# Twelve more gate products of the second experts made in the second recurrence, eleven of them kept in DRAM and fetched back

### Which function is being tuned?

```python
def step(state, inp):                          # second recurrence
    decay = jnp.exp(dt_t[..., None] * a)
    state = decay * state + dt_t[..., None] * b_t[:, None, :] * u_t[..., None]
    y_t = jnp.sum(state * c_t[:, None, :], axis=-1) + D_param * u_t
...
hg = jnp.einsum('bsd,eid->bsei', x, w_gate)    # second experts
hu = jnp.einsum('bsd,eid->bsei', x, w_up)
h = jax.nn.silu(hg) * hu
ye = jnp.einsum('bsei,edi->bsed', h, w_down)
y = jnp.einsum('bsed,bse->bsd', ye, combine).astype(x.dtype)
...
y = y + jnp.einsum('bsi,di->bsd', jax.nn.silu(g) * u, shared_down_w)
```

### What was edited?

Twelve more turns (4, 6, 8, 10, 12, 14, 16, 17, 19, 21, 23, 25) have their gate product made in the recurrence, at twelve more of its last 32 steps, in the same bank 5. Turn 12 is copied to a tile of weights that are no longer used. The other eleven are copied to one of two staging tiles, also in such weights, and stored to DRAM from there three steps later on SyncE's queue; a copy waits until the last store out of its staging tile has landed. In the turns the eleven are fetched back on the same queue: turns 4 and 6 to the staging tiles after the last store, each other one to the tile of an early gate that has been used (`BACK_IN`). The silu of such a turn waits for the fetch.

```diff
-EARLY_AT = {32: 1, 33: 3, 35: 5, 36: 7, 42: 9, 43: 11, 47: 13, 48: 18, 49: 20, 51: 15, 52: 22, 58: 24, 59: 26, 60: 28, 62: 30, 63: 32}
+EARLY_AT = {32: 1, 33: 3, 35: 5, 36: 7, 37: 6, 40: 4, 41: 10, 42: 9, 43: 11, 45: 8, 46: 17, 47: 13, 48: 18, 49: 20, 50: 14, 51: 15, 52: 22, 53: 16, 54: 12,
+            55: 19, 56: 21, 57: 23, 58: 24, 59: 26, 60: 28, 61: 25, 62: 30, 63: 32}
...
-GAM_SLOT = {3: 0, 10: 1, 15: 2}
+GAM_SLOT = {7: 0, 22: 1, 32: 2}
+KEPT = (6, 4, 10, 8, 17, 14, 16, 19, 21, 23, 25)
+KEEP_AT = {q + 3: m for q, m in EARLY_AT.items() if m in KEPT}
+BACK_IN = {4: "staging0", 6: "staging1", 8: 1, 10: 3, 14: 5, 16: 7, 17: 9, 19: 11, 21: 12, 23: 13, 25: 15}
...
+            def keep_gate(m):
+
+                k = KEPT.index(m)
+                sp.wait_ge(*expert("hg_copy{}", m))
+                sp.dma_start(gate_rows[k], STAGING[k % 2]).then_inc(gate_kept[k % 2], 16)
+
+            def gate_again(m):
+
+                k, other = KEPT.index(m), BACK_IN[m]
+                if m <= 6:
+                    for j in range(2):
+                        sp.wait_ge(gate_kept[j], 16 * ((len(KEPT) + 1 - j) // 2))
+                else:
+                    sp.wait_ge(*expert("hh{}", other))
+                sp.dma_start(GATED[m], gate_rows[k]).then_inc(gate_back[m], 16)
...
                 if q in RAW_AT:
                     raw_weights(RAW_AT[q])
+                if q in KEEP_AT:
+                    keep_gate(KEEP_AT[q])
...
+                    if (i, e) == (0, 3):
+                        for q in range(NQ, NQ + 3):
+                            if q in KEEP_AT:
+                                keep_gate(KEEP_AT[q])
+                        gate_again(4)
+                        gate_again(6)
                     weight_row(i, e)
+                    for m, other in BACK_IN.items():
+                        if m > 6 and i * E1 + e == other + W_SLOTS:
+                            gate_again(m)
...
             def gate_copy(m):
...
-                A(GATED[k], bank(5), ACT.Copy).then_inc(*done(f"hg_copy{e}", i))
+                if m in KEPT:
+                    k = KEPT.index(m)
+                    if k >= 2:
+                        act.wait_ge(gate_kept[k % 2], 16 * (k // 2))
+                A(STAGING[KEPT.index(m) % 2] if m in KEPT else GATED[m], bank(5), ACT.Copy).then_inc(*done(f"hg_copy{e}", i))
...
                 if q in EARLY:
-                    gate = GATED[EARLY.index(q)]
-                    act.wait_ge(*upto(f"hg_copy{e}", i))
+                    gate = GATED[q]
+                    if q in KEPT:
+                        act.wait_ge(gate_back[q], 16)
+                    else:
+                        act.wait_ge(*upto(f"hg_copy{e}", i))
                     A(gate, gate, ACT.Silu).then_inc(*done(f"silu{e}", i))
```

More of the change, by code:

```diff
@@ L449, in build @@
         c_loaded = [sem(f"c_loaded{k}") for k in range(C_RING)]
+        gate_rows = nc.dram_tensor("gate_products", (len(KEPT), P, N), f32, kind="Internal").ap()
+        gate_kept = [sem(f"gate_kept{k}") for k in range(2)]
+        gate_back = {m: sem(f"gate_back{m}") for m in KEPT}
         row_loaded = [sem(f"row_loaded{k}") for k in range(W_SLOTS)]
@@ L637, in build @@
         assert len(H_HI) == len(H_LO) == H_PARTS and len(HW) == H_RING
-        GATED = [chunk_of(DU, 0, 0), chunk_of(DU, 1, 0), chunk_of(DTG, 1, 0), chunk_of(DTG, 0, 0), chunk_of(DU, 0, 1), chunk_of(DU, 1, 1), chunk_of(DTG, 1, 1),
-                 ASIDE[:, 0:N], ASIDE[:, N:2 * N], HD[:, 0:N], chunk_of(DTG, 0, 1), TF[:, 0:N], chunk_of(DU, 0, 2), chunk_of(DU, 1, 2), chunk_of(DTG, 1, 2), chunk_of(DTG, 0, 2)]
-        assert len(GATED) == len(EARLY)
+        dead_at = wc_at["out"][0] - 3 * N
+        dead_weights = [wC[:, dead_at + k * N:dead_at + (k + 1) * N] for k in range(3)]
+        assert wc_at["diag"][0] + P <= dead_at
+        STAGING = dead_weights[1:]
+        GATED = {1: chunk_of(DU, 0, 0), 3: chunk_of(DU, 1, 0), 5: chunk_of(DTG, 1, 0), 7: chunk_of(DTG, 0, 0), 9: chunk_of(DU, 0, 1), 11: chunk_of(DU, 1, 1),
+                 13: chunk_of(DTG, 1, 1), 18: ASIDE[:, 0:N], 20: ASIDE[:, N:2 * N], 15: HD[:, 0:N], 22: chunk_of(DTG, 0, 1), 12: dead_weights[0], 24: TF[:, 0:N],
+                 26: chunk_of(DU, 0, 2), 28: chunk_of(DU, 1, 2), 30: chunk_of(DTG, 1, 2), 32: chunk_of(DTG, 0, 2)}
+        GATED.update({4: STAGING[0], 6: STAGING[1]})
+        GATED.update({m: GATED[other] for m, other in BACK_IN.items() if m > 6})
+        assert set(GATED) == set(EARLY) and set(BACK_IN) == set(KEPT)
         wd_part = lambda k: slice(k * WD_STEP, min((k + 1) * WD_STEP, WM))
@@ L1648, in gate_copy @@
                 i, e = divmod(m, E1 + 1)
-                k = EARLY.index(m)
                 act.wait_ge(*upto(f"hg{e}", i))
-                if k in GAM_SLOT:
-                    act.wait_ge(*upto("x_mamba", GAM_SLOT[k]))
-                A(GATED[k], bank(5), ACT.Copy).then_inc(*done(f"hg_copy{e}", i))
+                if m in GAM_SLOT:
+                    act.wait_ge(*upto("x_mamba", GAM_SLOT[m]))
+                if m in KEPT:
[3 more added lines that the diff above has]
+                A(STAGING[KEPT.index(m) % 2] if m in KEPT else GATED[m], bank(5), ACT.Copy).then_inc(*done(f"hg_copy{e}", i))
             for q in range(NQ):
@@ L2148, in _ @@
                     dve.wait_ge(*expert("h_lo{}", q - H_RING))
-                gate = GATED[EARLY.index(q)] if q in EARLY else SG[LATE.index(q) % 2]
+                gate = GATED[q] if q in EARLY else SG[LATE.index(q) % 2]
                 tt(bank(6 + k) if e < E1 else HW[q % H_RING], bank(6 + k), gate, ALU.mult).then_inc(*done(f"hh{e}", i))
```

### Where does the old version spend its time?

How to read it: one execution, slowest core, us unless ns; L and a number is a source line. 1 busy time by engine, 2 the same in 40 slices (tenths; PEclk the granted TensorE clock), 3 DMA queues, 4 the chain that set the end, 5 groups by cost and what they waited for, 6 DMA issues and landing times.

```text
span 634.7 us, 6680 instructions
## 1 busy us (share of the span) xinstructions
PE 552.9 (87%) x1866; PEld 309.6 (49%) x1866; DVE 519.2 (82%) x712; ACT 368.3 (58%) x620; POOL 399.2 (63%) x353
## 2 busy tenths in 40 slices
PE   6899988899899877987869778878887999999997
PEld 3333333476578432432323233334343677788885
DVE  1897987447879588999999999999995968866674
ACT  5853358776132699658656555655564577655553
POOL 1378874440000202599999999999974557766664
PEclk9999999898999999899979899899998999999999
DMA  7000005500210002222222333332323433545330
GB/s 262 0 2 1 1 1 205 217 0 2 67 68 1 1 3 72 100 66 82 69 66 91 98 97 97 116 95 69 98 69 117 128 108 116 168 115 147 107 116 17
DMA packets 23796, 51.59 MB, mean 81 GB/s; under 512 B 2896, under 2 KB 3184, under 8 KB 23248
## 3 DMA queue, kind: packets, MB, share of 16 engines
q1 hardware_dynamic: 23760, 51.17, 25.7%
HBM read 49.83 MB, written 1.33 MB: 81 GB/s over the span
## 4 chain that ended last, share of the span: by engine, by line
PE 45%; DVE 27%; ACT 10%; issue 9%; POOL 7%; DMA 1%; SPq 0%; DVEq 0%; POOLq 0%
PE ps L1185 20%; DVE arena L2082 10%; POOL arena L2162 6%; DVE arena L2057 5%; PE ps L1120 5%; DVE arena L1804 3%; PE ps L968 2%; PE ps L985 1%; DVE ps L1787 1%; PE ps L901 1%; PE ps L904 1%; PE ps L902 1%; PE ps L862 1%; PE ps L999 1%; PE ps L847 1%
## 5 line engine op out<-in xcount | busy, mean ns | idle before, releaser
L2162 POOL TENSOR_TENSOR arena<-arena 128x512 f32<-128x512 f32 x184 | 227.8, 1266 | 26.6 <-DVE arena L2082 15.1
L2082 DVE TENSOR_TENSOR_SCAN arena<-ps,carry,arena 128x512 f32<-128x512 f32 x128 | 157.6, 1282 | 0.0
L1619 ACT ACTIVATE ps<-arena,abase 128x512 f32<-128x512 f32 x128 | 88.3, 691 | 88.2 <-DVE arena L2082 88.2
L1120 PE MATMUL ps<-arena,core 128*128 128x512 f32 x256 | 129.7, 625 | 9.4 <-POOL arena L2162 8.7
L2318 POOL TENSOR_TENSOR h_lo<-arena,h_hi 128x512 fp32r<-128x512 f32 x68 | 88.4, 1302 | 56.3 <-ACT h_hi L1669 55.8
L1185 PE MATMUL ps<-x_parts,w_hi 128*128 128x512 f32 x272 | 106.3, 421 | 16.5 <-ACT arena L1653 14.3
L2057 DVE TENSOR_TENSOR arena<-ps,arena 128x1024 f32<-128x1024 f32 x64 | 77.7, 1216 | 2.8 <-PE ps L1225 2.6
L1120 PEld LDWEIGHTS ps<-arena,core 128*128 128x128 f32 x256 | 49.2, 199 | 58.9 <-POOL arena L2162 29.4
L2150 DVE TENSOR_TENSOR ps<-ps,arena 128x512 f32<-128x512 f32 x62 | 43.2, 696 | 38.7 <-PE ps L1185 32.2
L1185 PEld LDWEIGHTS ps<-x_parts,w_hi 128*128 128x128 f32 x272 | 51.5, 189 | 40.5 <-POOL arena L2162 12.1
L1683 ACT ACTIVATE arena<-ps 128x512 f32<-128x512 f32 x52 | 31.0, 596 | 41.2 <-PE ps L1185 41.1
(11 more groups left out here) (272 smaller groups left out, 1004.7 us busy)
## 6 DMA issues: line engine op xcount, KB each, us to landing
arena<-c_rows SPq DMA_DIRECT2D x64, 256.0 KB, 3.1
arena<-weight_rows SPq DMA_DIRECT2D x64, 256.0 KB, 3.3
arena<-in_wB SPq DMA_DIRECT2D x2, 2048.0 KB, 12.6
arena<-in_wD SPq DMA_DIRECT2D x8, 384.0 KB, 4.3
arena<-in_cstB SPq DMA_DIRECT2D x1, 1368.0 KB, 5.9
wC<-in_wC SPq DMA_DIRECT2D x1, 1056.0 KB, 16.9
x<-in_x SPq DMA_DIRECT2D x4, 256.0 KB, 5.2
arena<-slot_rows SPq DMA_DIRECT2D x4, 256.0 KB, 4.4
```

What stands on the lines that cost most here:

```text
L1120: mm(bank(c + 2 * (i % 2)), CORE_("eye"), PRC[:, (2 * q + c) % PR_RING, :], start=False, stop=(n == NS - 1)).then_inc(*done(f"y{n}_{c}", i))
L1619: A(bank(6 + c), ch(DTG[:, c, :], i), ACT.Exp, scale=ABASE[:, c * NS + n:c * NS + n + 1]).then_inc(*done(f"dec{n}_{c}", i))
L2082: nc.vector.tensor_tensor_scan(ST[:, k % ST_RING, :], bank(6 + c), DBU[:, (2 * q + c) % DBU_RING, :], CARRY[:, k:k + 1], ALU.mult, ALU.add ...
L2162: mul = lambda o, a, b: nc.gpsimd.tensor_tensor(o, a, b, ALU.mult)
```

### How long did it take before?

| | |
|---|---|
| median of 3 runs | 639.51 us (637.85 to 640.03) |
| the profiled execution: its own time / its span | 636.53 us / 634.7 us |
| granted TensorE clock, mean | 0.975 |
| busy over the span: PE / DVE / ACT / POOL | 87% / 82% / 58% / 63% |
| 400 to 440 us (recurrence), of 40 us: PE / DVE / ACT / POOL | 32.05 / 39.84 / 24.18 / 40.00 us |
| 560 to 600 us (turns), of 40 us: PE / DVE / ACT / POOL | 40.00 / 26.77 / 21.52 / 25.06 us |
| the two stages on the trace | first step's product (L2057) at 252.6 us, last at 477.0; first gate silu from a bank (L1683) at 483.6, last at 626.8 |

### Did it help?

Slower: a run takes 1.2% more time than it did.

The changed kernel takes 646.62 us (median of 5 runs, 644.84 to 650.54) against 639.51 us (5 runs, 637.85 to 642.48): a ratio of 1.0116, 95% interval 1.0075 to 1.0158. It is slower by some 7 us (1.1%), where 638.0 us was forecast.

What follows compares the result with a forecast made beforehand. It took TensorE to bound the experts' turns, with VectorE limiting what relief gains, and VectorE to bound the recurrence. A gain near 4 us less 2.5 us of friction gave -1.5 us, 638.0 us; range 633.5 to 642.

Steps and rivals of the forecast that it cites:

- The friction of the copies: In the recurrence: products sharing one bank wait for copies and delay the next spread; 3.4 us by share, 2.5 taken.
- thirteen new adjacent steps: In the recurrence: thirteen more adjacent steps with early products, at 0.26 us each, add 3.4 us; 2.5 taken.
- The strongest way to slower: In the recurrence: copies behind ScalarE's side work delay each next spread about 0.5 us, 6 us together, near 641.5; slower 0.23.
- The gain in the turns: After the recurrence: 8.4 us of TensorE work leaves the turns, but VectorE's need limits the gain to near 4 us.
- the 1.42 that the forecast took from their two durations: In gate-free turns: VectorE needs its two products, 0.72 + 0.70 = 1.42 us a turn, against TensorE's 1.40.
- the 0.7 us that were hoped for behind that step: Behind the output step after turn 22: perhaps 0.7 us more gained, besides at most 4.5 us ahead of it.
- Stores and fetches cost nothing: Stores and fetches of the early gate products: several turns of lead, so they should cost nothing.

### Why was the prediction wrong?

The forecast was 638.0 us, a gain of 4 us in the turns less 2.5 us of friction in the recurrence; measured were 646.6 us against 639.5.

- **The main cause: one product was put ahead of its input.** Turn 17's gate product is the first of the second chunk, and at step 46 of the recurrence the low part of that chunk's x isn't made yet; GpSimd finished it only at 425.76 us. TensorE works its instructions off in one order, so the spread of the next step (the matmul that hands VectorE its next row of B) stood behind the product for 5.1 us, and VectorE, which bounds the recurrence, lost 4.3 us there and 0.7 at the next step, where the matmuls ran 0.43 us apart instead of 0.23. With only this wait taken away (that product made from the first chunk's x) the kernel took 0.33% more than before instead of 1.16%, 5.3 us less; with turns 12 and 17 exchanged, 0.41% more. The forecast priced all new steps alike, at what the old ones had cost per wait, and never asked of each new product whether its input is there. That is the step that failed. The trace of the kernel before already held it: TensorE was through step 46 at 417.67 us, and that low part was ready at 422.79, 5.1 us later.
- **The friction of the copies** was forecast at 2.5 us: 2.6 us of late spreads over ten waits for a copy, 0.26 for each, times thirteen new adjacent steps, and somewhat less taken. Both factors were misread. Of the 2.6 us only 0.16 lie behind a copy; the other two late spreads, of 1.42 and 1.01 us, stand at 258.70 and 332.92 us, ahead of the first copy at 370.7. And the new table has a product right behind another one's step 24 times against 9, so fifteen times more. So the size of this term had no row behind it, and that it came within a factor of about two is luck. The mechanism (all early products share one bank, the next product waits for the copy, the spread queues behind) is what the trace shows. With the wait for the chunk gone the recurrence was still 3.2 us longer than before (227.6 against 224.4) with turns 12 and 17 exchanged, and 4.2 in the run with the product from the first chunk; counted from step 32 on, where the early products stand, 4.3 and 5.2. So the term was too small by 0.7 to 2.7 us, by how it is counted.
- **Where the friction fell.** A wait for a copy has no one price: before, ten of them took 14.9 us of TensorE and 0.16 of VectorE; in the changed kernel eight took 10.1 us, and five late spreads cost VectorE 3.5 us besides the wait for the chunk. The two dearest lie behind copies that stand behind other ScalarE work: those steps were 1.29 us longer than the usual 3.48 with the copy behind a square that waits for TensorE, and 1.24 with it behind the router's activations. With the copies put ahead of that work, on top of the exchange of turns 12 and 17, no late spread was left behind a copy, the recurrence took 223.4 us and the kernel 0.56% less than before. The strongest way to slower that was named, each of the twelve copies making the next spread about 0.5 us late, 6 us in all, was the right place, but not what carried the result.
- **The gain in the turns** was forecast at 4 us instead of the 8.4 us of TensorE work taken out, because VectorE would become the limit. That direction held: with the twelve products made nowhere the kernel gained 0.51%, 3.3 us (0.8 to 5.7 by the interval), in the trace 2.7 us between turn 1 and the end. All of it came out up to the output step behind turn 22; the 0.7 us that were hoped for behind that step didn't come (96.7 us to the end, before 96.6). But the limit was named only in part. From turn 1 to turn 4 VectorE's products followed each other every 1.33 us before the change already (not the 1.42 that the forecast took from their two durations), so nothing came out up to turn 5 (6.52 us both times). And at turn 14 ScalarE holds the silu for 4.0 us, two table loads of 1.28 around a logarithm and an exponential; TensorE, which used to make gate products ahead in that time, now idles 2.6 us. No run takes these loads away, so this limit is read from the trace and not shown by an experiment. The Trainium skill, "ScalarE: Activation LUTs", section "Table sets: the hidden batching unit", has logarithm and exponential in one set; the trace agrees, one load of 1.28 us stands ahead of both and one behind, for silu.
- **In the changed kernel's own profile the turns gave nothing at all** (140.8 us against 140.6). Behind that pause, 2.64 us here, TensorE's granted clock was 0.50 from 535 to 540 us, the 1.2 GHz level, and turns 16 to 19 took 7.2 us instead of 4.6 in the run without the products. In four of the five variants that were run the turns took 137.8 to 138.3 us from turn 1 to the end, in the fifth 139.1, so this is not a fixed price of the change; how often it is paid in the timed runs wasn't measured.
- **Stores and fetches cost nothing** was right as far as the runs resolve it: without all 22 of them the kernel took 1.11% more than before (0.65 to 1.57), against 1.16%.

The sum as measured on the profiles: from step 32 on the recurrence lost 9.0 us (5.0 for the one wait, about 4 for late copies); the steps ahead of it were 0.8 us shorter and what stands behind it 1.5 us, neither traced to the change. That is 6.7 us, against 7.1 us in the medians.

### What carries over to other kernels?

Work that is moved into the idle time of an engine must be placed by when its inputs are made on the other engines as they really run, not by the step at which the program lists them: an engine that lags makes its parts a step or two late, and one early instruction in an in-order queue stops what the bottleneck waits for. Before an average is taken as a price per wait, look at where each wait stands; here most of it lay ahead of the first copy. When moved work needs a copy out of one shared bank, put that copy ahead of the copying engine's other work; here that turned a kernel 0.41% slower than before into one 0.56% faster. Both of these have the two turns exchanged, which overwrites sixteen columns of a weight still in use; a kernel with the copies ahead and that tile elsewhere wasn't run. And before a bottleneck is relieved, look for what the second engine and the longest latency chain (here two table loads) leave of it.

### What did the runs show of the hardware?

- TensorE paused for 2.60 to 2.64 us at the same place, around turn 14, in the six profiles with fewer gate products in the turns. Its granted clock fell to 0.50 in or behind the pause in two of them (2.64 us in the changed kernel, 2.63 with turns 12 and 17 exchanged) and stayed at 1.00 in four (2.60 us in three, 2.64 with turn 17's product from the first chunk). So the length of the pause doesn't tell them apart, and what does wasn't settled. From turn 1 to the end the two took 140.8 and 139.1 us, the four 137.8 to 138.3. The Trainium skill, "TensorE: Matmul & The Clock Gate", part 1, has the clock follow how busy the engine has been; the trace agrees in that both falls looked at in the changed kernel (0.50 from 424 to 430 us and from 535 to 540 us) stand in or behind a pause, of 5.13 and 2.64 us.
- Twenty-two further transfers of 256 KB took a median of 3.6 us (stores) and 3.8 us (eight of the fetches) to landing. The transfers of the same size on the same queue that were there before took 3.2 and 3.4 us (rows of C, weights of the turns) instead of 3.1 and 3.3. All transfers together moved 224 GB/s from 510 to 520 us. Without the twenty-two the kernel took 645.1 us instead of 646.6, which the intervals don't tell apart.
